# Routing by halves inside the expert block of two top-k stages

## The edit

`route` and `chosen_experts` become one phase, `top_moe`, without a barrier between them. It routes sequences 0 to 3 and 4 to 7 apart, each half with its own logits, index, index transfer and mixing weights. For the first top-k stage (`turned=HALF`) the first half is normed, turned, summed and split in the soft combine before it, now `combine_and_turn`; the second top-k stage has `turned=0`. The gate and the turned biases are prepared once, in the load phase. The key and value products and their copies move between the turns of the second half; GpSimd's remainders of those weights move behind its last expert. In both attentions the score tiles of a head are multiplied in the order 3, 0, 2, 1, not 0, 3, 2, 1.

```diff
 # attend, TensorE
-                    for i in (0, 3, 2, 1):
+                    for i in (3, 0, 2, 1):
...
 # combine_and_turn, TensorE: after the matmuls of sequence b
+                    if b == HALF + 1:
+                        turn_tokens(0)
+                        turn_tokens(1)
+                    if b == HALF + 2:
+                        turn_tokens(2)
+                        turn_tokens(3)
 # combine_and_turn, ScalarE
+                def xt_high(b):
+                    act.wait_ge(s_turned, b + 1)
+                    nc.scalar.copy(xt_hi[:, b], xt_bank[b % 2][:]).then_inc(s_xh, 1)
...
+                    nc.scalar.activation(xt_full[:, b % 2], xt_bank[b % 2][:], ACT.Copy,
+                                         accum_out=core.sums[:, b:b + 1]).then_inc(s_sum, 1)
...
+                for b in range(4):
+                    rows_copy(b)
+                rows_copy(4)
+                rows_copy(5)
+                norm_root(core, act, st, first_tiles, s_var, s_root, 1)
+                rows_copy(6)
+                rows_copy(7)
+                for b in range(HALF):
+                    xt_high(b)
 # combine_and_turn, VectorE
+                for b in range(HALF):
+                    add(b)
+                    stats(b)
+                dve.wait_ge(s_stat, TT * HALF)
+                norm_chain(core, dve, Links(dve, s_chain), st, first_tiles, s_var, s_root, 1)
+                add(HALF)
+                normed(0)
+                normed(1)
+                stats(HALF)
+                add(HALF + 1)
+                normed(2)
+                normed(3)
+                stats(HALF + 1)
+                xt_low(0)
+                xt_low(1)
+                add(HALF + 2)
+                stats(HALF + 2)
+                xt_low(2)
+                xt_low(3)
+                add(HALF + 3)
+                stats(HALF + 3)
...
 # top_moe, transfers
+                def choice_of(g):
+                    sp.wait_ge(s_ix, g + 1)
+                    sp.dma_start(choice[0:1, 8 * HALF * g:8 * HALF * (g + 1)].rearrange("o (b k) -> o b k", b=HALF),
+                                 index[:, g]).then_inc(s_ch, 16)
+                    sp.wait_ge(s_ch, 16 * (g + 1))
...
+                choice_of(0)
                 for b in range(2):
                     experts = experts_of(b)
                     load_weights(experts, b)
                     load_biases(experts, b)
+                choice_of(1)
 # top_moe, TensorE
+                if turned:
+                    logits(0)
+                if att is not None:
+                    pe.wait_ge(s_kv_in, 48)
+                    pe.transpose(bank[5][:, 0:P], wkd[:], ident[:]).then_inc(s_kd, 1)
+                    pe.wait_ge(s_kdt, 1)
+                    kv_part(0)
+                    kv_part(1)
+                for b in range(turned, B):
+                    turn_tokens(b)
+                    if b == HALF + 1 and turned:
+                        mixes(0)
+                    if b == HALF and not turned:
+                        logits(0)
+                    if b == HALF + 1 and att is not None:
+                        kv_part(2)
+                if att is not None:
+                    kv_part(3)
+                if not turned:
+                    mixes(0)
+                logits(1)
+                mixes(1)
+                pe.wait_ge(s_xl, B - turned)
 # top_moe, ScalarE
+                if turned:
+                    exponential(0)
+                norm_root(core, act, st, tiles, s_var, s_root, 1)
+                if att is not None:
+                    act.wait_ge(s_kd, 1)
+                    nc.scalar.copy(wkd_t[:], bank[5][:, 0:P]).then_inc(s_kdt, 1)
+                    kv_copy(0)
+                for b in range(turned, B):
+                    xt_high(b)
+                    if b == HALF and not turned:
+                        exponential(0)
+                    if b > HALF and att is not None:
+                        kv_copy(b - HALF)
+                exponential(1)
 # top_moe, VectorE
+                if turned:
+                    logits(0)
+                norm_chain(core, dve, link, st, tiles, s_var, s_root, 1, meanwhile=(lambda: choose(0)) if turned else None)
+                normed(turned)
+                normed(turned + 1)
+                if turned:
+                    weigh(0)
+                for b in range(turned, B):
+                    if b + 2 < B:
+                        normed(b + 2)
+                    xt_low(b)
+                    if turned and b == HALF + 1:
+                        copy_mix(0)
+                    if not turned and b == HALF - 1:
+                        logits(0)
+                    if not turned and b == HALF:
+                        choose(0)
+                    if not turned and b == HALF + 1:
+                        weigh(0)
+                if not turned:
+                    copy_mix(0)
+                logits(1)
+                choose(1)
+                weigh(1)
+                copy_mix(1)
...
 # load_stream: gate and the biases of the top-k stages, last in the queue, turned and copied
+                sp.dma_start(core.gate[:], top["gate_w"]).then_inc(s_top, 16)
+                sp.dma_start(top_b1[:], top["b1"].rearrange("e (k p) -> (e k) p", p=P)).then_inc(s_top, 16)
+                sp.dma_start(top_b2[:], top["b2"]).then_inc(s_top, 16)
...
 # build
-            top_moe(core, "t1", top, att)
+            top_moe(core, "t1", top, HALF, att)
             attention(core, att)
-        top_moe(core, "t2", top, out=out.rearrange(as_tiles, p=P))
+        top_moe(core, "t2", top, 0, out=out.rearrange(as_tiles, p=P))
```

More of the change, by code:

```diff
@@ L101, in __call__, with norm_chain @@
         self.engine.wait_ge(self.semaphore, self.count)
-def norm_chain(core, dve, link, st, tiles, s_var, s_root, turn, rms=False):
+def norm_chain(core, dve, link, st, tiles, s_var, s_root, turn, rms=False, meanwhile=None):
     nc, bn = core.nc, core.tile_stats[:, tiles]
@@ L120, in norm_chain @@
         nc.vector.tensor_scalar(ve, var, EPS, None, ALU.add).then_inc(s_var, 1)
+    if meanwhile is not None:
+        meanwhile()
     dve.wait_ge(s_root, turn)
@@ L654, in soft_moe @@
         if att is None:
-            combine(core, pre, combine_t, expert_out, half_inv)
+            combine_and_turn(core, pre, combine_t, expert_out, half_inv)
         else:
@@ L1110, in _ @@
                 steps(step, dve.Fori)
[L1113 to L1184, removed]
@@ L1367, in _, with combine_and_turn @@
                 stats(HALF + 3)
-def top_moe(core, pre, w, att=None, out=None):
+def combine_and_turn(core, pre, combine_t, expert_out, half_inv):
     nc, x, ident, bank = core.nc, core.x, core.ident, core.bank
[L1375 to L1394, removed]
+    turned, out, xt_bank = bank[0:3], bank[3:6], bank[6:8]
+    xt_hi, xt_lo = core.pair_hi, core.pair_lo
+    ST = SLOTS // P
     with ExitStack() as ctx:
@@ L1399, in sem @@
         def sem(name):
[L1400 to L1412, removed]
@@ L1424, in route @@
[L1424 to L1433, removed]
@@ L1435, in route @@
-        with nc.Block() as block:
[L1436 to L1446, removed]
-                sp.dma_start(choice[0:1, :].rearrange("o (b k) -> o b k", b=B), index[:]).then_inc(s_ch, 16)
-                sp.wait_ge(s_ch, 16)
-            @block.gpsimd
-            def _(pool):
-                if att is not None:
-                    pool.wait_ge(s_q_in, 16)
-                    pool.sem_inc(s_seen, 1)
-                    nc.gpsimd.tensor_scalar(wq, wq, DH ** -0.5, None, ALU.mult).then_inc(s_qs, 1)
+            return core.sem(f"{pre}c_{name}")
@@ new lines, in combine_and_turn, with _, turn, turn_tokens @@
+        s_sum = sem("summed")
+        with nc.Block() as block:
+            @block.tensor
+            def _(pe):
+                def turn(b):
+                    if b >= 3:
+                        pe.wait_ge(s_tc, b - 2)
+                    flat = expert_out[:, b].rearrange("p e s -> p (e s)")
+                    for k in range(ST):
+                        ins = pe.transpose(turned[b % 3][:, P * k:P * k + P], flat[:, P * k:P * k + P], ident[:])
+                    ins.then_inc(s_t, 1)
+                def turn_tokens(b):
+                    pe.wait_ge(s_xn, b + 1)
+                    if b >= 2:
+                        pe.wait_ge(s_xl, b - 1)
+                    for t in range(TT):
+                        ins = pe.transpose(xt_bank[b % 2][:, P * t:P * t + P], xn[:, b, t], ident[:])
+                    ins.then_inc(s_turned, 1)
+                turn(0)
+                turn(1)
+                for b in range(B):
+                    if b + 2 < B:
+                        turn(b + 2)
+                    pe.wait_ge(s_tc, b + 1)
+                    if b >= 3:
+                        pe.wait_ge(s_x, TT * (b - 2))
+                    for t in range(TT):
+                        cols = slice(P * t, P * t + P)
+                        for k in range(ST):
```

(183 more changed lines are left out.)

126 lines of the change are left out of this document (34 added, 92 removed).

## What the kernel has to compute

```python
x = x + 0.5 * soft_moe(layernorm(x))       # 8 experts, 64 slots each
x = x + attention_alibi(layernorm(x))      # 16 heads of 64
x = x + 0.5 * soft_moe(layernorm(x))
x = x + 0.5 * top2_moe(layernorm(x))       # first top-k stage
x = x + attention_latent(layernorm(x))     # k, v = (x @ w_kv_down) @ w_kv_up
x = x + 0.5 * top2_moe(layernorm(x))       # second top-k stage, same weights

def top2_moe(h):                           # one choice of experts per sequence
    probs = softmax(h.mean(axis=1) @ gate_w)
    top_w, top_i = top_k(probs, 2)
    top_w = top_w / top_w.sum()
    return sum(top_w[e] * (gelu(h @ w1[e] + b1[e]) @ w2[e] + b2[e]) for e in top_i)
```

## Where the time went without the edit

| what | before |
|---|---|
| time, median of 3 (lowest, highest) | 2072.56 us (2072.28, 2073.17) |
| the profiled execution's own time | 2074.7 us |
| span of the profiled execution | 2072.9 us |
| TensorE matmul, busy | 1894.8 us (91%) |
| VectorE, busy | 1743.4 us (84%) |
| ScalarE, busy | 1446.3 us (70%) |
| GpSimd, busy | 151.4 us (7%) |
| granted TensorE clock, mean | 0.97 |

### Profiler output for the unedited kernel

One profiled execution on the slowest core, in us unless ns is written; L12 is line 12 of the kernel. 1 busy time (PEld: TensorE's weight loads), 2 busy tenths in 40 slices (PEclk: granted clock), 3 DMA queues, 4 the chain that ended last, 5 costly groups with the idle time before them and its releaser, 6 DMA issues. The chain is left out here.

```text
span 2072.9 us, 44846 instructions
## 1 busy us (share of the span) xinstructions
PE 1894.8 (91%) x13339; PEld 1480.8 (71%) x13339; DVE 1743.4 (84%) x5153; ACT 1446.3 (70%) x3803; POOL 151.4 (7%) x132
## 2 busy tenths in 40 slices
PE   4989899999999999969997797999999999999599
PEld 3877777777777777748876475677777777777377
DVE  6877889999999999967774698989999998999587
ACT  3547377778777778745571686778777787787487
POOL 0012300000000000000030430000000000000043
PEclk9999999999999999989998799999999999999799
DMA  2002100000000000000021230000000000000032
GB/s 68 1 7 78 37 12 4 8 8 3 10 8 3 11 6 5 1 21 1 1 61 33 66 98 26 12 4 8 11 3 8 8 3 11 6 5 1 11 112 82
DMA packets 69109, 44.72 MB, mean 22 GB/s; under 512 B 9449, under 2 KB 61793, under 8 KB 68961
## 3 DMA queue, kind: packets, MB, share of 16 engines
q1 hardware_dynamic: 68960, 43.17, 7.3%
HBM read 32.58 MB, written 2.10 MB: 17 GB/s over the span
## 5 line engine op out<-in xcount | busy, mean ns | idle before, releaser
L452 ACT ACTIVATE a_prob<-a_prob,a_neg_max 128x512 f32<-128x512 f32 (+3 forms) x1024 | 571.6, 562 | 251.3 <-DVE a_neg_max L528 251.3
L528 DVE CUSTOM_DVE_ANT_0 a_prob<-bank,a_rel 128x512 f32<-128x512 f32 (+3 forms) x1024 | 430.5, 486 | 13.1 <-issue 12.2
L376 PE MATMUL bank<-ident,a_prob 128*128 128x128 f32 x2560 | 374.9, 277 | 18.9 <-DVE a_prob L557 8.0
L376 PEld LDWEIGHTS bank<-ident,a_prob 128*128 128x128 f32 x2560 | 290.7, 141 | 108.5 <-ACT a_pt L457 44.5
L557 DVE TENSOR_SCALAR a_prob<-a_prob,a_inv 128x512 f32<-128x512 f32 (+3 forms) x1024 | 314.8, 382 | 4.5
L393 PE MATMUL bank<-a_pt,a_v 128*64 128x512 f32 (+3 forms) x2048 | 303.9, 439 | 0.0
L393 PEld LDWEIGHTS bank<-a_pt,a_v 128*64 128x64 f32 x2048 | 135.9, 136 | 152.7 <-issue 119.1
L457 ACT COPY a_pt<-bank 128x512 f32<-128x512 f32 x384 | 218.3, 569 | 4.8 <-PE bank L376 4.8
L452 ACT ACTIVATION_READ_ACCUMULATOR a_prob<-a_prob,a_neg_max 128x1 f32 x1024 | 198.5, 194 | 0.0
L337 PE MATMUL bank<-a_k_pair,a_q_pair 64*128 64x128 f32 (+3 forms) x1024 | 181.2, 347 | 10.0 <-DVE a_k_pair L544 7.0
L535 DVE COPY a_pt<-bank 128x512 f32<-128x512 f32 x256 | 175.0, 684 | 6.2 <-PE bank L376 6.2
(11 more groups left out here) (287 smaller groups left out, 3706.3 us busy)
## 6 DMA issues: line engine op xcount, KB each, us to landing
t_w<-in_L_ffn_w SPq DMA_DIRECT2D x64, 256.0 KB, 3.9
early<-in_L_ffn_w SPq DMA_DIRECT2D x32, 256.0 KB, 2.9
a_xt_seq<-pair_hi SPq DMA_DIRECT2D x64, 64.0 KB, 1.8
a_xt_seq<-pair_lo SPq DMA_DIRECT2D x64, 64.0 KB, 1.9
x_tokens<-in_L_attn_x SPq DMA_DIRECT2D x4, 512.0 KB, 7.2
out<-x_tokens SPq DMA_DIRECT2D x8, 256.0 KB, 2.4
early<-in_L_attn_w_qkv SPq DMA_DIRECT2D x2, 512.0 KB, 4.5
a_wo<-in_L_attn_w_out SPq DMA_DIRECT2D x2, 512.0 KB, 4.5
```

The costliest lines, as they stand in the source:

```text
L376: ins = pe.transpose(turn_to[c][:, col:col + P], prob[:, ring, u, src:src + P], ident[:])
L452: nc.scalar.activation(tile, tile, ACT.Exp, bias=neg_max[:, ring, o:o + 1], scale=-1.0, accum_out=total[:, ring, o:o + 1]).then_inc(s_e, 1)
L528: nc.vector.tensor_tensor_reduce(out=prob[:, ring, u, at:at + size], in0=score_at(u, i), in1=rel[:, T - size:T], scale=-slope, scalar=-MAS ...
```

## Measured

Faster: a run takes 0.83% less time than it did.

| what | after |
|---|---|
| time, median of 4 (lowest, highest) | 2054.78 us (2054.15, 2057.62) |
| the kernel before beside it, median of 4 | 2072.42 us |
| ratio of the times | 0.9917 (95% interval 0.9900 to 0.9934) |
| the profiled execution's own time, and its span | 2057.62 us, 2055.8 us |

A forecast was written before the change was run, and what follows sets the result against it. The prediction put the gain where TensorE stands still, between second combine or routing and the first expert matmul of both top-k stages: -8 - 6 + 0.5 = -13.5 us, giving 2059 us, 2051 to 2067 in 8 cases of 10.

The forecast's parts named there:

- The last stage: Second top-k stage: index leaves at 1956 instead of 1960.80 us, first expert matmul at 1966.5 instead of 1972.77; 6 us saved.
- The first top-k stage: Second combine to first expert matmul: that matmul at 1156 instead of 1164.34 us, 8 us earlier with the longer combine counted.
- The combine's growth: Second combine: 6 us longer, since VectorE's first-half chain, four remainders and the turns do not quite fit beside the matmuls.
- The way to a slower kernel: Turn stalls lengthen combine by 15 us; index behind four attention weights starts first-stage experts 12 us later: 2079 us; slower 0.06.
- the experts after the routing only shift: Last stage, after the first expert matmul: experts run back to back and only shift; no term in the sum.
- The new order of the score tiles: Attention score matmuls: gives nothing, as VectorE's 1024 score reductions idled only 13.1 us in all and do not wait for scores.
- The load stage: Load phase at the kernel's start: 0.5 us longer by its last small transfers.

## Afterwards

### Why the prediction was right, and where a step was wrong

The main cause of the 17.6 us is that the expert weights are asked for by an index that exists before the second half is routed. With both index transfers held until the second half had its index, and nothing else undone, the kernel took 2069.07 us instead of 2054.78: 14.3 of the 17.6 us were gone by the medians (12.4 by the ratios to the kernel before, 0.9977 and 0.9917). In that kernel the experts of the first stage started 6.5 us later and those of the last stage 6.8 us later.

- The last stage. The forecast was an index that leaves at 1956 us instead of 1960.80, weights asked for 3.0 us behind it (3.2 measured), and a matmul 7.5 us behind those: 6 us saved. Measured: 7.8 us from the last output product to the first expert matmul (35.9 to 28.1 us). The early index brought 6.8 of it; the block without a phase end, the index still late, brought 1.0. The term was too small because the way from the first weight transfer to the matmul was taken over as 7.5 us and is 5.8: the weights reached GpSimd 3.8 us after they were asked for, not 4.9, and its split took 0.61 + 1.26 us, not 0.82 + 1.58. The index came as forecast, 19.1 us behind the last output product (19.2 by the forecast), but by luck: the turn at 1952.54, taken for the fifth, is the sixth (the fifth is at 1950.91), 1.6 us too late, and the way from that turn to the index, taken as 3.5 us, is 4.9 (1941.49 to 1946.43 after).
- The first top-k stage. The forecast put the first expert matmul at 1156, 8 us earlier, with a combine longer by 6 us. Measured: 1153.98, 10.4 us earlier, with a combine longer by 3.4 us. From the combine's end to the experts the forecast made 27.4 us, and 27.3 were measured. The combine's growth was the mis-sized term: it is the turns themselves, 2 x 1.05 us, and one wait of 1.08 us for a remainder of VectorE. The rest of VectorE's added work fitted beside the matmuls. Turning the half in the combine pays 3.7 us net: with the old combine put back the experts started 7.0 us later behind a combine 3.4 us shorter.
- The way to a slower kernel named two things. TensorE stalling at each turn in the combine: it waited once, 1.08 us. And the first stage's index being held up by the attention weights queued before it: its transfer left at 1132.52 us and the expert weights were asked for at 1138.18, 5.7 us later, against 3.2 in the last stage, and against 3.3 in the first stage when both index transfers were held and left long after those weights. That cost nothing, since the second half's routing ended last, at 1153.49.
- The step that failed is that the experts after the routing only shift: it was said of the last stage, and the sum has no term for them in either. In the first top-k stage they got slower, 99.7 to 103.1 us. The change moved GpSimd's three remainders of the next attention's weights behind its last expert weights, and VectorE's instructions stretched beside them. With the remainders left out the experts took 97.2 us and the kernel 2048.85 us, so the late remainders cost 5.9 us: 3.0 us of added waits of TensorE, and some 2 us, an estimate, because its granted clock was 0.50 (1.2 GHz) for 6.0 us behind a wait of 2.1 us, and 1.00 there without the remainders; the rest is not assigned. Part of the 5.9 us the kernel before paid beside the first sequence, so the move lost 3.4. The Trainium skill, page "SBUF — State Buffer", section "SBUF: two separate sides", speaks of a read and write port pair that VectorE and GpSimd share, an exclusive lock held for a whole instruction, and counts VectorE instructions with two inputs in that memory, beside a GpSimd instruction that reads it, among those that need it. The trace agrees: the one-column instruction with two such inputs took 2.08 us instead of 0.22 while GpSimd ran, and the one with a single such input before it took 0.20.
- The new order of the score tiles was forecast to give nothing, because VectorE did not wait for scores. With the old order put back the kernel took 2055.68 us against 2054.78, within the measurement. Yet the second attention took 2.4 us less in the trace after (617.3 to 614.9 us). All of it lies at the six places where the stage's loop comes round: there the step from one output product to the next was 12.1 to 12.3 us before and 11.7 to 11.9 after, where the other steps are 9.77 in both. These steps were long in the kernel with the old combine, which has the new order, and short in the one with the old order. So some 2 us of what the traces differ by are not the change's design; what sets them was not found, nor whether they stand in every execution.
- The load stage was forecast 0.5 us longer. The first turn behind it moved from 23.14 to 23.32 us, and the same 0.17 us stood already in the first token tiles' arrival, so the added transfers cost nothing that can be seen.

The sum, by stages of the two traces: 7.8 us from the last stage, 14.5 - 3.4 from the first combine and routing, 2.4 from the loop's passes, less 3.4 lost in the first stage's experts. The forecast of 13.5 us was right in mechanism and sign. It came out low by 3 us in the combine and the first routing, by 2 in the last stage and by 2.4 at the loop's passes; the loss of 3.4 us in the experts hid part of that, so that 13.5 lies as near to 17.6 as it does is in part luck.

### What to carry to other kernels

Where a load is addressed by a result, make the first loads depend on as little as possible: half of the routing was enough to start the experts some 6.5 us earlier in each stage, and the second half then ran beside the transfer. Work that is moved into an earlier stage is free only as far as that stage's bounding engine does not carry it; here that was the turns. When helper work moves on GpSimd, look at what VectorE runs beside its new place, and at what the helper waits for: the same three instructions cost 5.9 us at the end, and with them put early TensorE waited 11.5 us.

### What was not expected of the hardware

The steps where a loop comes round differ between the traces. The steady step of the attention is 9.77 us in all of them, but where the loop comes round it is 11.66 to 11.98 us in some and 12.07 to 12.39 in others, the same score order or not, some 3 us over the stage. By the rows the vector engine idles at that place without a wait to show: 1.33 us before, 0.83 us after. What does it is open: no run varied it alone, and each kernel has one trace while its times spread by 2 to 5 us, so it is not shown that it belongs to the build and not to the execution.

The same lengthening showed inside the routing. In the first top-k stage the weights came early enough for GpSimd to split them while VectorE still normalised the last sequence. The timeline of VectorE in the kernel after, the earlier four tiles and the last four:

```profile
1137.21 1.81 DVE L1813 TENSOR_SCALAR t_xn<-x_tokens,t_st_mean,t_st_rstd 128x128 f32<-128x128 f32 x4 [0.15 <-DVE t_diag L1843]
...
1143.09 3.71 DVE L1813 TENSOR_SCALAR t_xn<-x_tokens,t_st_mean,t_st_rstd 128x128 f32<-128x128 f32 x4
```

In the last stage, with GpSimd idle, four tiles take 1.10 us; here they took 1.81 and 3.71, each beside GpSimd's work, and TensorE waited 3.2 us for the last. With both index transfers held until the second half had its index, GpSimd was idle at the last four, and they took 1.11 us. These instructions read one tensor in that memory, so two inputs are not the only form that is held up. The Trainium skill, page "SBUF — State Buffer", section "Who interferes with whom", names tensor_scalar among the instructions that can enter a mode with both ports and then contend with GpSimd; the trace agrees for this form with 3.71 against 1.10 us. A block for the whole of a GpSimd instruction the earlier four do not show: they ended at 1139.02 us, and GpSimd's instruction beside them ran from 1137.14 to 1139.91, though GpSimd's spans are rough. What it cost was not run apart; in the kernel with the held transfers the second half's mix came 25.4 us behind the combine's end, here 26.8, so some 1.4 us.
